# TensorE's signals on a drain behind the last matmul, in the first stage of a macaron block

## The diff under test

In the first stage (`ffn[0] == 0`) a drain of TensorE is issued behind the last matmul of each group of products, and the semaphore is raised on the drain. In the other stages the semaphore stays on the matmul. The places are the transposes, the logits, the gates and the ups of both halves, the positions and the down products: eight drains in a group. The matmuls and their order are the same.

```diff
         @block.tensor
         def _(pe):
+            def done(mm):
+
+                return pe.drain() if ffn[0] == 0 else mm
+
...
                         mm = pe.transpose(PT[:, part * GT + j * P:part * GT + (j + 1) * P], src(part, j), ident[:, :])
-                mm.then_inc(s, 1)
+                done(mm).then_inc(s, 1)
...
                         mm = pe.matmul(PL[:, j * 2 * E:(j + 1) * 2 * E], xT[u][:, a, t], GW[:, :, :], start=(a == 0), stop=(a == 1))
-                mm.then_inc(s_logits, 1)
+                done(mm).then_inc(s_logits, 1)
...
-                product(gates[0:SW, :], [SGW[:, 0, w], SGW[:, 1, w]], xh).then_inc(s_shared_gates, 1)
+                done(product(gates[0:SW, :], [SGW[:, 0, w], SGW[:, 1, w]], xh)).then_inc(s_shared_gates, 1)
                 if ffn[0] == 1 and c == 1:
                     pe.wait_ge(s_shared_hidden, n * UNITS + 1)
-                product(ups[0:SW, :], [SUW[:, 0, w], SUW[:, 1, w]], xh).then_inc(s_shared_ups, 1)
+                done(product(ups[0:SW, :], [SUW[:, 0, w], SUW[:, 1, w]], xh)).then_inc(s_shared_ups, 1)
...
-                mm.then_inc(s_positions, 1)
+                done(mm).then_inc(s_positions, 1)
...
-                mm.then_inc(s_shared_out, 1)
+                done(mm).then_inc(s_shared_out, 1)
```

## The program it belongs to

```python
def ffn(x):                                   # gate_w 128x8, Wg/Wu 8x128x352, Wd 8x352x128, Sg/Su 128x176, Sd 176x128
    logits = x @ gate_w
    top_v, top_i = jax.lax.top_k(logits, 2)
    combine = scatter(softmax(top_v))         # tokens x 8 experts
    d = einsum('tei,eih->teh', silu(x Wg_e) * (x Wu_e), Wd)
    expert_out = einsum('te,teh->th', combine, d)
    shared = silu(x @ Sg) * (x @ Su) @ Sd
    return expert_out + shared

x = x + 0.5 * ffn(layernorm(x))
x = x + attention(layernorm(x))               # 16 heads of 8, running sums over 256 tokens
x = x + 0.5 * ffn(layernorm(x))
```

## The kernel as it stood

| what | value |
|---|---|
| time, median of 3 runs | 1292.78 us (1290.2 to 1293.03) |
| the profiled execution's own time | 1297.31 us |
| its span | 1295.6 us |
| mean granted TensorE clock | 0.904 |
| PE busy | 1001.4 us (77%) |
| VectorE busy | 929.0 us (72%) |
| ScalarE busy | 665.6 us (51%) |
| GpSimd busy | 847.3 us (65%) |
| scatters of the rows (L463), both layers | 256 of 986 ns, 252.4 us |
| granted clock in 60 to 80 us / 140 to 160 us | 1.00 / 0.76 |

### Its profile

How to read it: one execution, slowest core, us unless ns; L and a number is a source line. 1 busy time by engine, 2 the same in 40 slices (tenths; PEclk the granted TensorE clock), 3 DMA queues, 4 the chain that set the end, 5 groups by cost and what they waited for, 6 DMA issues and landing times. The chain is left out here.

```text
span 1295.6 us, 32114 instructions
## 1 busy us (share of the span) xinstructions
PE 1001.4 (77%) x8972; PEld 749.9 (58%) x8973; DVE 929.0 (72%) x2439; ACT 665.6 (51%) x1459; POOL 847.3 (65%) x876
## 2 busy tenths in 40 slices
PE   2656664999999927788888888788854999999930
PEld 1334343899989813455555554455532899888830
DVE  6778673667666635788889888888863666676637
ACT  4556541555555523465556555564430555555635
POOL 3577673777777835467777777776753677777740
PEclk9799796999999969889989998998975999999975
DMA  9411113222222211001101111100004222222229
GB/s 279 83 52 47 48 53 81 73 77 77 80 73 79 70 50 33 17 28 39 33 33 33 49 33 35 39 23 19 17 25 83 69 77 75 77 76 80 66 82 320
DMA packets 103328, 86.90 MB, mean 67 GB/s; under 512 B 13717, under 2 KB 95055, under 8 KB 103278
## 3 DMA queue, kind: packets, MB, share of 16 engines
q1 hardware_dynamic: 85870, 52.41, 15.1%
q0 software_dynamic: 17408, 33.87, 8.0%
HBM read 45.01 MB, written 43.30 MB: 68 GB/s over the span
## 5 line engine op out<-in xcount | busy, mean ns | idle before, releaser
L471 POOL DMA_INDIRECT expert_results<-ey,eidx x288 | 295.1, 1024 | 71.3 <-issue 63.2
L463 POOL DMA_INDIRECT routed_rows<-row,idx x256 | 252.4, 986 | 73.6 <-issue 69.2
L1063 DVE SCALAR_TENSOR_TENSOR ehT<-eh,ehT 128x768 f16<-128x768 f32 x144 | 138.0, 958 | 152.8 <-ACT ehT L655 152.8
L650 ACT ACTIVATE esil<-PSUM 128x768 f32<-128x768 f32 x144 | 116.8, 811 | 239.1 <-PE PSUM L774 237.8
L772 PE MATMUL PSUM<-eT,WGU 128*128 128x256 f16 x864 | 237.7, 275 | 1.5 <-issue 0.2
L773 PE MATMUL PSUM<-eT,WGU 128*128 128x256 f16 x864 | 237.4, 275 | 0.0
L774 PE MATMUL PSUM<-eT,WGU 128*128 128x256 f16 x864 | 237.3, 275 | 0.0
L485 POOL TENSOR_TENSOR space<-qk,val 128x1152 f32<-128x1152 f32 x64 | 138.3, 2172 | 95.3 <-DVE shift L1106 67.5
L772 PE MATMUL PSUM<-WD,ehT 128*128 x864 | 163.5, 220 | 7.5 <-DVE ehT L1063 6.7
L773 PE MATMUL PSUM<-WD,ehT 128*128 x864 | 161.6, 220 | 0.0
L774 PE MATMUL PSUM<-WD,ehT 128*128 x864 | 161.1, 219 | 0.0
(11 more groups left out here) (192 smaller groups left out, 2383.6 us busy)
## 6 DMA issues: line engine op xcount, KB each, us to landing
xe<-routed_rows SPq DMA_DIRECT2D x144, 130.0 KB, 2.2
space<-expert_results SPq DMA_DIRECT2D x64, 256.0 KB, 3.6
expert_results<-ey,eidx POOLq DMA_INDIRECT x288
X<-in_L_attn_x_dram SPq DMA_DIRECT2D x16, 256.0 KB, 4.8
routed_rows<-row,idx POOLq DMA_INDIRECT x256, 2.3
out_dram<-X SPq DMA_DIRECT2D x16, 256.0 KB, 4.5
routed_rows<-pad_rows SPq DMA_DIRECT2D x24, 130.0 KB, 5.4
space<-in_L_ffn_Wg_dram SPq DMA_DIRECT2D x1, 1408.0 KB, 9.0
```

What stands on the lines that cost most here:

```text
L463: pool.indirect_dma_start(routed, bass.IndirectOffsetOnAxis(ap=idx[u][:, k, j:j + 1], axis=0), row[u][:, j, :], None).then_inc(s_scattered ...
L471: pool.indirect_dma_start(result, bass.IndirectOffsetOnAxis(ap=eidx[u][:, h:h + 1], axis=0), ey[u][:, h, :], None, bounds_check=K * T - 1, ...
L650: act.activation(esil[u][:, :], PSUM[:, 1536 * u:1536 * u + 768], ACT.Silu, scale=2.0 ** -(SX + SWT)).then_inc(s_block_silu, 1)
L1063: return dve.scalar_tensor_tensor(out=dst, in0=src, scalar=float(2 ** scale), in1=high, op0=ALU.mult, op1=ALU.subtract)
```

## Expected

The prediction took the first stage to be bound by the ring of engines that makes the indices GpSimd waits for. Three borders, 0.84 us a group, over 12 groups gave 10 us; forecast 1301.5 us, range 1294 to 1308.

## On the chip

Run time went up by 1.4%.

The changed kernel takes 1312.0 us (median of 8 runs, 1310.15 to 1315.3), the kernel before 1294.1 us (8 runs, 1290.2 to 1300.02). The ratio is 1.0137, 95% interval 1.0114 to 1.016: slower by about 18 us.

A forecast was written before the change was run, and what follows sets the result against it.

The forecast's parts named there:

- GpSimd's tickets wait for the indices, and the delay of group 13's reaches the end in full: First stage: seven groups' tickets start late, the last at 175.99 us; then GpSimd never waits, so group 13's delay passes on.
- Each drain holds the next product until the last matmul has ended: TensorE, first stage: with a drain the gates-to-ups step becomes about 0.50 us instead of 0.22 us, +0.28 us.
- Three borders at 0.28 us, 0.84 us a group: Positions to gates, gates to ups, ups to down: 3 x 0.28 = 0.84 us a group, plus hundredths for the signal.
- Over 12 groups, 10 us: First stage: 0.84 x 12 = 10 us over 12 to 13 groups; 4 to 6 us if a drain empties sooner.
- The other five drains fall where TensorE waits, and cost nothing: Drains behind logits, transposes and the first half of the shared products fall where TensorE waits for shT 1.9 to 2.4 us.
- The sum ended there, with the clock at nothing: The loss was summed from borders alone, 10 us; a luckier clock appeared only in the faster case, ending at 1289 us.
- The way to the other side, that a signal on a matmul comes later than one on a drain: VectorE's positions wait (0.38 us a group) and ScalarE's waits shrink 0.1 to 0.2 us; 1289 us with luckier clock; faster 0.10.

## Review

### Why the prediction was wrong

The changed kernel is slower mainly because each drain holds TensorE's next product until the last matmul has ended. TensorE's run from the positions to the end of the down products (the stretch), in which it never waits and on which the next group's indices hang, grew from 2.95 to 3.85 us in every group at full clock, and twelve of them lie ahead of the index that decides the stage's end: 10.8 us. The prediction had this part. It forecast 1301.5 us, 8.7 us above the 1292.8 us then known; measured were 1312.0 us, 17.9 us above the kernel before (1294.1 us in eight runs) and above the range's upper end of 1308 us.

- **GpSimd's tickets wait for the indices, and the delay of group 13's reaches the end in full.** Right: group 13's ticket moved by 19.5 us, the last ticket by 19.1 us.
- **Each drain holds the next product until the last matmul has ended.** Right, and the main cause of the loss. With all drains kept and all signals back on the matmuls the kernel still took 1314.4 us against 1297.0. With only the three drains behind positions, second gates and second ups it took 1310.8 against 1294.9 us; with only the other five 1297.5 against 1297.0 us.
- **Three borders at 0.28 us, 0.84 us a group.** Nearly right in sum: the stretch grew by 0.90 us. The parts were other ones: 0.22 us from positions to gates, 0.24 from gates to ups, 0.39 from ups to the down products. The weight load was counted as 0.12 us ahead of the matmul, but the matmul is recorded 0.01 us after its load; instead 0.07 us lie between the recorded end of the old matmul and the new load (70.13 + 0.38 to 70.58). Ahead of the down products it is 0.20 us (71.05 + 0.38 to 71.63). The Trainium skill, page "TensorE: Matmul & The Clock Gate", section "Step-by-step: what each phase is for", says that TensorE pulls weight loads ahead of matmuls in flight, under conditions that it names, and that the end of one matmul overlaps the start of the next. The trace agrees: without a drain the load starts 0.01 us after the start of the matmul ahead of it, and with one only after that matmul's recorded end.
- **Over 12 groups, 10 us.** Twelve stretches, those of groups 1 to 12, lie ahead of group 13's index; at 0.90 us they make 10.8 us. This is seen nearly alone in the profile with the three drains of the stretch: no more time at half clock than before (6.4 us of it ahead of the index, before 7.5), and the index 9.8 us later. The forecast of 8.7 us was below the prediction's own sum, as it left room for a drain that empties sooner; none did.
- **The other five drains fall where TensorE waits, and cost nothing.** Right from group 3 on, wrong in groups 0 to 2. In groups 3 to 9 of the kernel before TensorE waits 1.7 us or more for VectorE's shT ahead of the first gates, and 1.9 to 2.1 us for VectorE's choice ahead of the positions. In groups 0 to 2 it has no wait ahead of the positions, and VectorE's waits for the positions grew by 2.1 us in the three groups (1.86, 1.05 and 1.05 us before, 2.75, 1.64 and 1.66 us after).
- **The sum ended there, with the clock at nothing, and this is the step that failed.** The clock was taken as a chance that might help the other side, not as a term of this one. The time the stretches spent at half clock, beyond their length at full clock, was 7.5 us before (7.4 in a second profile) and 13.7 us after: 6.2 us more. The 19.5 us by which group 13's index came later are these 6.2, the 10.8 of the stretches, the 2.1 of the first groups and 0.2 for the drain's later signal in the others, to within 0.3 us. Of the 17.9 us between the medians, 5 us are left beside the 10.8 and the 2.1. The clock of whole executions points the same way: in ten executions of the changed kernel its mean was 0.883 to 0.896, in 25 of the kernel before 0.897 to 0.911. But the first stage's fall from 0.85 to 0.80 makes only some 0.007 of the 0.012 between the two profiles (an estimate, 0.05 over 192 of 1309 us); the rest lies in stages that are the same. With six more matmuls in TensorE's wait ahead of the positions, no stretch was slow in either kernel, the changed kernel took 1306.3 us, and the distance to the kernel before with the same matmuls was 12.4 us.
- **The way to the other side, that a signal on a matmul comes later than one on a drain.** It isn't so: VectorE starts 0.27 us after the positions' matmuls with the signal on the matmul and 0.30 us with it on the drain.

That the three drains' holding costs about 11 us by itself is shown, by the runs with three and with five drains and by the stretch in the traces. That the five others cost 2 us in the first three groups is shown in the traces; the medians of the kernel with these five alone (0.5 us, interval -2.3 to 4.3 us) neither show nor exclude it. What stays open is the rest: that the remaining 5 us are the clock is argued and not shown. It rests on single profiles, on the mean clock of the executions, and on a pair of kernels with two side effects that pull against each other: GpSimd's scatters took up 3.1 us of the distance, and longer waits for the positions, in part from added matmuls at half clock, put in 3.8 us. The time at half clock also differs between profiles of kernels with drains: 13.7, 10.5 and 11.7 us in the three that have the five drains outside the stretch, with a granted clock of 0.79 to 0.80 in 24 to 216 us, but 7.9 us and 0.84 in the one with only the three inside it, and this was its fastest execution, 12 us below the next. With the five drains alone that profile had its last ticket 6.8 us later than before, and yet the medians differ by 0.5 us; why isn't known. How the drains lower the clock wasn't isolated.

### What to carry to other kernels

A drain behind a group of products is no free place for a signal: it costs nothing where the engine waits anyway, but between two products that follow each other it costs what the overlap was worth, here 0.2 to 0.4 us each. Count the borders in the stretches that nothing else hides, and multiply by the number of passes. Read the first passes by themselves: here the wait that hides five drains is missing in three of sixteen groups. Where a kernel hovers between the two clocks, give the clock a term and a range of its own, taken from the profiles of several executions: here it is the likely source of 5 of 18 us, and one program scattered by 12 to 17 us.

### What the runs showed of the hardware

The border from the second ups to the down products costs more than the one from gates to ups (0.39 against 0.24 us at full clock), though the matmuls ahead of both are the same. In the program two semaphore waits stand behind the first of these drains and none behind the second. In group 1 one of the two waits is left out (the one for VectorE's addition, which has no group to wait for yet), and there the border is 0.46 us with the three drains alone (40.46 to 40.92 us) and 0.49 us with the signals on the matmuls, not 0.59 to 0.61 us as from group 2 on. So the second wait goes with 0.1 us or more behind a drain, though it was met long before; without a drain the border is 0.22 us with both waits. No run was made for this alone. At half clock the border grew more: from 81.87 to 82.74 us it is 0.87 us, before 0.43 us.

Six added matmuls of 512 columns in each of 15 groups, work without use, made the kernel before a little faster: 1293.9 against 1297.0 us, ratio 0.9967 with an interval that ends at 0.9988. Where the gain lies isn't shown. In its profile no stretch is slow, but the first stage isn't shorter: the last ticket came at 199.03 us, before at 196.92 and 197.05 us.
